# Two maxima, two crossings: the steps of a quantised feed-forward split over two stages

### Which function is being tuned?

```python
def fake_quant_weight(w, bits=8):
    qmax = 2.0 ** (bits - 1) - 1
    scale = jnp.max(jnp.abs(w)) / qmax          # one step for the whole matrix
    wq = jnp.clip(jnp.round(w / scale), -qmax - 1, qmax) * scale
    return wq
def qat_lora_linear(x, W, b, A, B):
    return x @ fake_quant_weight(W).T + b + 2.0 * (x @ A.T) @ B.T
x = x + tanh(g_xattn[0]) * attention0(layernorm(x), ctx, Wq, Wkv, Wout, mask)   # 16 heads
h = gelu(qat_lora_linear(layernorm(x), W_fc, b_fc, A_fc, B_fc))                # 256 -> 1024
x = x + tanh(g_ffn[0]) * qat_lora_linear(h, W_proj, b_proj, A_proj, B_proj)     # 1024 -> 256
x = x + tanh(g_xattn[1]) * attention1(layernorm(x), ctx, Wq1, Wkv1)
x = x + tanh(g_ffn[1]) * experts(layernorm(x), routing, w1, w2)                # 16 experts, 64 tokens each
```

### What does the change do?

The crossing is split: the first matrix's maximum (one column) crosses and gives its steps in the attention's loop, ahead of other VectorE work there. The second matrix's maximum is taken in that loop in two halves, and its crossing and steps come inside the feed-forward. Both integer conversions run in two halves with a signal for each. `output(f)` runs six blocks behind `hidden(f)` instead of three. The second block of splits on GpSimd is 2 ahead of the second matrix, 2 behind it and 1 later, where it was 0, 8 and 1. Both blocks of the second layer norm's tokens are normalised behind the attention. The numbers of fillers change, PSUM banks are exchanged, and one probability copy goes from ScalarE to VectorE.

```diff
-        COPY_ACT = (1, 3, 5, 7)
-        RB = (4, 5, 0, 1)
-        WARMUP = 9
+        COPY_ACT = (1, 3, 7)
+        RB = (4, 5, 0, 7)
+        WARMUP = 15
...
+        def pe_maxima_as_rows(pe, i, to):
+            for j, col in enumerate(((0,), (1, 2))[i]):
+                pe.wait_ge(absmax, col + 1)
+                last = pe.transpose(bank(to)[0:1, j * P:j * P + P], wmx[:, col:col + 1], ident[:, :])
+            last.then_inc(absmax_rows, 1)
+        def dve_row_maximum(dve, i, to):
+            dve.wait_ge(absmax_rows, i + 1)
+            dve.tensor_reduce(wtop[0:1, i:i + 1], bank(to)[0:1, 0:P + i * P], AX.X, ALU.max).then_inc(row_max, 1)
+        def pe_maximum_spread(pe, i, to):
+            pe.wait_ge(row_max, i + 1)
+            pe.matmul(bank(to)[:, 2 * P:2 * P + 1], ones[0:1, 0:P], wtop[0:1, i:i + 1], start=True, stop=True).then_inc(max_spread, 1)
+        STEP = 4
+        def dve_steps(dve, i, to):
+            col = bank(to)[:, 2 * P:2 * P + 1]
+            dve.wait_ge(max_spread, i + 1)
+            dve.tensor_scalar(wsc[:, 0, i:i + 1], col, 1.0 / 127.0, None, ALU.mult).then_inc(step_size, 1)
+            dve.tensor_scalar(wsc[:, 2, i:i + 1], col, 0.5 / 127.0, None, ALU.mult).then_inc(step_size, 1)
+            dve.wait_ge(step_size, STEP * i + 2)
+            dve.reciprocal(wsc[:, 1, i:i + 1], wsc[:, 0, i:i + 1]).then_inc(step_size, 1)
+            dve.reciprocal(wsc[:, 2, i:i + 1], wsc[:, 2, i:i + 1]).then_inc(step_size, 1)
...
+        def pool_integers(pool, w, to, which, i, scaled, ready):
+            pool.tensor_scalar(w, w, wsc[:, 1, which:which + 1], ROUND, ALU.mult, ALU.add).then_inc(scaled, 1)
+            pool.wait_ge(scaled, i + 1)
+            pool.tensor_scalar(to, w, -ROUND, 1.0, ALU.add, ALU.mult).then_inc(ready, 1)
...
-            pool.wait_ge(step_size, 2)
-            pool.tensor_scalar(wfc, wfc, wsc[:, 1, 0:1], ROUND, ALU.mult, ALU.add).then_inc(fc_scaled, 1)
-            pool.wait_ge(fc_scaled, 1)
-            pool.tensor_scalar(fc_int, wfc.rearrange("p (k f) -> p k f", k=KT), -ROUND, 1.0, ALU.add, ALU.mult).then_inc(fc_ready, 1)
+            pool.wait_ge(step_size, 3)
+            for i in range(2):
+                pool_integers(pool, wfc.rearrange("p (k f) -> p k f", k=KT)[:, :, i * FF // 2:(i + 1) * FF // 2],
+                              fc_int[:, :, i * FF // 2:(i + 1) * FF // 2], 0, i, fc_scaled, fc_ready)
...
-                    keep_busy(pe, 2 + c % 2, 4)
+                    keep_busy(pe, 2 + c % 2, 4 if c < 4 else 8)
...
                 if c == 4:
                     weighted(1)
                     inverse_spread(1)
-                    pe_maxima_as_rows(pe, bank(1)[0:2, 0:P])
+                    pe.wait_ge(s_masked, 6 * HC)
+                    pe_maxima_as_rows(pe, 0, 1)
                 if c == 5:
                     pe.wait_ge(ones_set, 1)
-                    pe_maxima_spread(pe, bank(1)[:, P:P + 2])
+                    pe_maximum_spread(pe, 0, 1)
                 if c == 6:
                     pe.wait_ge(ld_attn1, 16)
+                    projected(0)
                     inverse_spread(2)
-                    weighted(2)
-                    projected(0)
-            pe.wait_ge(x_attn0, 1)
+            weighted(2)
             inverse_spread(3)
             weighted(3)
+            pe.wait_ge(step_size, STEP)
             projected(1)
...
             for c in range(CHUNKS):
                 if c + 2 < CHUNKS:
                     masked(c + 2)
+                if c == 5:
+                    dve_row_maximum(dve, 0, 1)
+                if c == 6:
+                    dve_steps(dve, 0, 1)
                 if c % 2 == 1:
                     inverse(c // 2)
...
+                if c in (3, 5):
+                    normalised(c // 2 - 1)
                 if c == 3:
-                    normalised(0)
                     dve.wait_ge(ld_pj, 16)
-                    greatest(dve, 1, wpj)
-                if c == 5:
-                    dve_row_maxima(dve, bank(1)[0:2, 0:P])
-                if c == 6:
-                    dve_steps(dve, bank(1)[:, P:P + 2])
-                if c == 7:
-                    dve.wait_ge(gates_ready, 2)
-                    added(0)
-                    dve.wait_ge(x_attn0, 1)
-                    dve_block_stats(dve, 1, 0)
-                if c == 5:
-                    normalised(1)
+                    greatest(dve, 1, wpj[:, 0:FT * P])
+                    greatest(dve, 2, wpj[:, FT * P:])
+            dve.wait_ge(gates_ready, 2)
+            added(0)
+            dve.wait_ge(x_attn0, 1)
+            dve_block_stats(dve, 1, 0)
             normalised(2)
-            dve.wait_ge(att_ready, 3)
-            dve_block_normed(dve, 1, 0)
             normalised(3)
             added(1)
...
             dve_block_stats(dve, 1, 1)
-            dve_block_normed(dve, 1, 1)
+            dve.wait_ge(att_ready, NPAIR)
+            for n in range(NT):
+                dve_block_normed(dve, 1, n)
...
             for f in range(FT):
+                if f == 1:
+                    dve_row_maximum(dve, 1, 2)
+                if f == 2:
+                    dve_steps(dve, 1, 2)
+                    dve.tensor_scalar(wsc[:, 3, 0:1], bank(2)[:, 2 * P:2 * P + 1], scal[:, 2:3], 1.0 / 127.0, ALU.mult, ALU.mult).then_inc(gate_step, 1)
...
-        SPLIT = (0, 0, 8, 9, KT * E)
+        SPLIT = (0, 2, 4, 5, KT * E)
...
-            pool.tensor_scalar(wpj, wpj, wsc[:, 1, 1:2], ROUND, ALU.mult, ALU.add).then_inc(pj_scaled, 1)
-            pool.wait_ge(pj_scaled, 1)
-            pool.tensor_scalar(pj_int, wpj.rearrange("p (f d) -> p f d", f=FT), -ROUND, 1.0, ALU.add, ALU.mult).then_inc(pj_ready, 1)
+            pool.wait_ge(step_size, STEP + 3)
+            for i in range(2):
+                pool_integers(pool, wpj.rearrange("p (f d) -> p f d", f=FT)[:, i * FT // 2:(i + 1) * FT // 2],
+                              pj_int[:, i * FT // 2:(i + 1) * FT // 2], 1, i, pj_scaled, pj_ready)
...
             for f in range(3):
                 hidden_lora(f)
+            pe_maxima_as_rows(pe, 1, 2)
+            keep_busy(pe, 3, 8)
             for f in range(3, FT):
                 hidden(f)
                 hidden_lora(f)
-                output(f - 3)
-                if f == 6:
+                if f == 3:
+                    pe_maximum_spread(pe, 1, 2)
+                if f <= 5:
+                    keep_busy(pe, 3, 4)
+                if f == 5:
                     lora_hidden((0, 1, 2, 3))
-            for f in range(FT - 3, FT):
+                if f > 5:
+                    output(f - 6)
+            for f in range(FT - 6, FT):
                 output(f)
...
-                if f == 1:
-                    act.wait_ge(step_size, 2)
+                if f == 4:
+                    act.wait_ge(step_size, STEP + 3)
                      act.wait_ge(ld_lora_b, 16 * 2)
...
-            keep_busy(pe, 7, 6)
+            keep_busy(pe, 7, 3)
```

More of the change, by code:

```diff
@@ L51, in build @@
         nmax, esum, rsum = sb("nmax", [P, 2, HC]), sb("esum", [P, NT, H]), sb("rsum", [P, NT, H])
-        wmx, wtop, wsc = sb("wmx", [P, 2]), sb("wtop", [2, 3]), sb("wsc", [P, 4, 2])
+        wmx, wtop, wsc = sb("wmx", [P, 3]), sb("wtop", [1, 2]), sb("wsc", [P, 4, 2])
         nm1, ri1 = sb("nm1", [P, NT]), sb("ri1", [P, NT])
@@ L456, in projected @@
             def projected(n):
-                if n == 0:
-                    pe.wait_ge(step_size, 1)
                 for m in range(KT):
                     pe.wait_ge(att_ready, KT * n + m + 1)
-                    last = pe.matmul(bank(1 + 5 * n)[:, 0:D], attT[:, m, n * P:n * P + P], wout0T[:, m, :],
+                    last = pe.matmul(bank(6 - 5 * n)[:, 0:D], attT[:, m, n * P:n * P + P], wout0T[:, m, :],
                                      start=(m == 0), stop=(m == KT - 1))
@@ L514, in _ @@
                     inverse_spread(1)
-                    pe_maxima_as_rows(pe, bank(1)[0:2, 0:P])
+                    pe.wait_ge(s_masked, 6 * HC)
+                    pe_maxima_as_rows(pe, 0, 1)
                 if c == 5:
                     pe.wait_ge(ones_set, 1)
-                    pe_maxima_spread(pe, bank(1)[:, P:P + 2])
+                    pe_maximum_spread(pe, 0, 1)
                 if c == 6:
                     pe.wait_ge(ld_attn1, 16)
+                    projected(0)
                     inverse_spread(2)
-                    weighted(2)
-                    projected(0)
-            pe.wait_ge(x_attn0, 1)
+            weighted(2)
             inverse_spread(3)
             weighted(3)
+            pe.wait_ge(step_size, STEP)
             projected(1)
-            project(2, 0, wk1, ctxT, C).then_inc(k1_mm, 1)
+            project(5, 0, wk1, ctxT, C).then_inc(k1_mm, 1)
             for k in range(KT):
@@ L568, in added @@
                 dve.wait_ge(wo_mm, n + 1)
-                dve.scalar_tensor_tensor(out=xs[:, n, :], in0=bank(1 + 5 * n)[:, 0:D],
+                dve.scalar_tensor_tensor(out=xs[:, n, :], in0=bank(6 - 5 * n)[:, 0:D],
```

(14 more changed lines are left out.)

### What did one profiled run look like?

How to read it: one execution, slowest core, us unless ns; L and a number is a source line. 1 busy time by engine, 2 the same in 40 slices (tenths; PEclk the granted TensorE clock), 3 DMA queues, 4 the chain that set the end, 5 groups by cost and what they waited for, 6 DMA issues and landing times.

```text
span 157.7 us, 4227 instructions; the slowest of 8 cores (151.4 to 157.7 us)
## 1 busy us (share of the span) xinstructions
PE 137.4 (87%) x1718; PEld 100.2 (64%) x1719; DVE 57.1 (36%) x223; ACT 72.8 (46%) x267; POOL 84.5 (54%) x78
## 2 busy tenths in 40 slices
PE   6499795786889985989987899898999999999991
PEld 2184453665557774878752699585677776868650
DVE  0634899444346372542158695010001010101012
ACT  3025998542387353145000168819172827365410
POOL 3641661092799999207999960999807910000000
PEclk9959997589999999598558999999999999999999
DMA  4999999999999999999940019999999995000001
GB/s 114 211 311 315 323 354 337 357 324 353 341 337 355 341 339 349 351 326 351 324 154 0 4 10 303 347 318 314 328 320 345 341 345 247 4 0 4 0 0 67
DMA packets 6276, 38.90 MB, mean 247 GB/s; under 512 B 721, under 2 KB 994, under 8 KB 1906
## 3 DMA queue, kind: packets, MB, share of 16 engines
q1 hardware_dynamic: 6258, 38.64, 73.4%
HBM read 38.38 MB, written 0.26 MB: 245 GB/s over the span
## 4 chain that ended last, share of the span: by engine, by line
PE 56%; POOL 16%; DVE 10%; ACT 8%; issue 4%; DMA 4%; DVEq 0%; SPq 0%; POOLq 0%
PE ps L1211 18%; PE ps L1195 15%; POOL ring L732 9%; ACT ring L631 5%; PE ps L344 5%; DMA ring<-attn_w 4%; PE ps L1220 2%; PE ps L1174 2%; PE ps L496 2%; DVE region L1011 2%; POOL ring L406 2%; POOL ring L742 2%; PE ps L1117 2%; DVE region L1009 2%; POOL ring L740 1%
## 5 line engine op out<-in xcount | busy, mean ns | idle before, releaser
L732 POOL TENSOR_TENSOR ring<-ring 128x1024 bf16<-128x1024 f32 x32 | 59.6, 1898 | 11.1 <-DMA ring<-experts 10.8
L1316 ACT ACTIVATE region<-ps,rest_sb 128x64 f32<-128x64 f32 x128 | 27.3, 357 | 6.8 <-PE ps L1195 6.7
L1211 PE MATMUL ps<-ring,region 128*64 128x256 f32 x256 | 29.6, 382 | 0.5 <-issue 0.5
L1195 PEld LDWEIGHTS ps<-region,ring 128*128 128x128 bf16 x768 | 23.5, 98 | 4.4 <-issue 4.3
L1195 PE MATMUL ps<-region,ring 128*128 128x64 bf16 x768 | 24.9, 193 | 1.3 <-issue 1.3
L1211 PEld LDWEIGHTS ps<-ring,region 128*64 128x64 f32 x256 | 17.8, 137 | 10.6 <-issue 2.1
L1288 DVE SCALAR_TENSOR_TENSOR region<-ps,gsl,region 128x256 bf16<-128x256 f32 x8 | 3.9, 484 | 52.2 <-ACT region L1324 49.2
L344 PE MATMUL ps<-identb 128*128 128x128 bf16 x174 | 17.1, 243 | 0.0
L344 PEld LDWEIGHTS ps<-identb 128*128 128x128 bf16 x174 | 12.6, 109 | 1.9 <-issue 1.0
L631 ACT ACTIVATE ring<-ring,nmax 128x120 f32<-128x120 f32 x32 | 12.2, 387 | 1.8 <-DVE nmax L543 1.8
L1324 ACT ACTIVATE region<-ps,gsl 128x256 bf16<-128x256 f32 x8 | 3.8, 474 | 19.6 <-PE ps L1211 19.6
(11 more groups left out here) (231 smaller groups left out, 208.2 us busy)
## 6 DMA issues: line engine op xcount, KB each, us to landing
ring<-experts SPq DMA_DIRECT2D x32, 1024.0 KB, 24.1
ring<-ffn_w SPq DMA_DIRECT2D x2, 512.0 KB, 7.7
ring<-ffn_w SPq DMA_DIRECT2D x1, 1024.0 KB, 11.4
region<-attn_w SPq DMA_DIRECT2D x1, 1024.0 KB, 14.4
ring<-attn_w SPq DMA_DIRECT2D x2, 376.0 KB, 6.7
rest_sb<-rest SPq DMA_DIRECT2D x1, 294.5 KB, 9.9
xs<-x SPq DMA_DIRECT2D x1, 256.0 KB, 3.3
ring<-attn_w SPq DMA_DIRECT2D x1, 256.0 KB, 6.8
```

What stands on the lines that cost most here:

```text
L732: pool.tensor_tensor(w1b[s][:, k, :, 0], w1[s][:, k, :], w1b[s][:, k, :, 1], ALU.subtract).then_inc(w1_ready, 1)
L1195: last = pe.matmul(bank(e % 4)[:, j * CAP:j * CAP + CAP], w1b[s][:, k, j * P:j * P + P, t], xg[:, k, i, e, :], start=(k == 0 and (t, i) == ...
L1211: last = pe.matmul(bank(4 + r % 2)[CAP * i:CAP * i + CAP, 0:D], h[e % 4][:, j, :], w2[e % SLOTS][:, j, :], start=(j == 0), stop=(j == EF - ...
L1316: last = act.activation(h[e % 4][:, j, :], bank(e % 4)[:, j * CAP:j * CAP + CAP], ACT.Gelu_apprx_tanh, bias=b1T[:, e, j:j + 1])
```

### How fast was the old version?

| what | us |
|---|---|
| median of 3 runs (lowest to highest) | 158.74 (158.51 to 160.16) |
| the profiled execution: its time; span of its slowest core | 159.76; 157.7 |
| spans of the eight cores | 151.4 to 157.7 |
| busy: TensorE, VectorE, ScalarE, GpSimd | 137.4, 57.1, 72.8, 84.5 |
| chain that ended last: TensorE, GpSimd, VectorE, ScalarE | 56%, 16%, 10%, 8% |

### What happened to the run time?

Run time went up by 6.9%.

The changed kernel takes 170.84 us (median of 4 runs, 169.16 to 171.14), the kernel before 159.45 us beside it: a ratio of 1.069, with a 95% interval of 1.049 to 1.090. It is slower by 11 us. The forecast was 155.4 us.

The account below looks back on a forecast made before the run. The front was taken as bound by a chain through all engines, later by GpSimd alone; 1.5 - 0.5 + 1.5 + 0.7 + 0.2 = 3.4 us gained gave 155.4 us, range 153.6 to 157.6 us.

Parts of the forecast that it names:

- the expert stage, in which TensorE is busy nearly throughout, carries it to the end: Expert stage: the 3.4 us gained ahead of it were to last to the kernel's end.
- The other side: Feed-forward: second matrix's steps queue, output stalls some 3 us, fillers add 2 us: about 161 us; slower by over 1%: 0.07.
- 1.5 us at the feed-forward's start: Front: the first matrix's own crossing and token normalisation outside the attention's VectorE queue were to gain 1.5 us.
- 0.7 us from the warm-up: First projections: additional warm-up was to keep the clock on cores that lost it, gaining 0.7 us.
- the larger fillers: Attention loop: fillers cost about 0.4 us of TensorE, to be given back where clock 0.50 was granted at 26 to 29 us.
- 1.5 us at the reciprocal root: Second layer norm: only four splits left ahead of the root were to gain 1.5 us (61.0 against 59.45 us).
- 0.5 us for the feed-forward: Feed-forward: 0.5 us charged for the later second matrix, with six of eight output steps behind the loop.
- 0.2 us from fewer fillers in the routing: Routing: three fillers fewer were to gain 0.2 us.
- The sum of 3.4 us: Whole kernel: 1.5 - 0.5 + 1.5 + 0.7 + 0.2 = 3.4 us gained, carried through the expert stage to the end.

Follow-up runs that it names:

- the one with the splits moved back: The changed kernel with SPLIT = (0, 4, 8, 9, 32) instead of (0, 2, 4, 5, 32), as many splits ahead of the routing as before: 157.42 us, ratio 0.985.

### Why was the prediction wrong?

**The main cause.** One VectorE instruction of 0.33 us, a plain float32 multiplication of 16x256 numbers from SBUF to SBUF that the change does not touch, was held up while GpSimd worked through its splits of the experts' matrices without a gap: on most cores to the end of the split in progress, and on one core of the traced execution (on one to three of each execution, by their spans) to the end of the whole run. The change moved four of these splits, of 1.86 us each, from ahead of the second layer norm to behind the routing's start. Before, GpSimd did 11 of them in a row, was done at 92.8 us on one core, and the multiplication came at 94.9 us, while GpSimd waited for data. After, the next data had landed by the time they were wanted, and it did 23 in a row, from 67.0 to 109.6 us; the multiplication, due at 91.1 us, ended on that core at 109.7 us, 18.7 us later. The experts' second matmuls need VectorE's next result, so TensorE stood still for 14.6 us, and the kernel's time is that of its slowest core. Moving the four splits in the kernel before, and nothing else, gave 172.2 us (ratio 1.077); with that multiplication given to ScalarE the changed kernel took 156.16 us (0.974); with a pause of 0.2 us in GpSimd's run at the right moment it took 156.35 us (0.975); with the multiplication on VectorE in the form that also sums it took 156.08 us (0.975).

Point by point:

- *The step that failed: "the expert stage, in which TensorE is busy nearly throughout, carries it to the end".* In the experts' first microseconds TensorE depends on VectorE's sums of gates, and these stand in the queue behind the bias multiplication. I had priced the splits only where they were on the chain (1.5 us saved at the reciprocal root) and took them as free in the routing, since GpSimd was off the chain there. Their price there was a neighbour's wait: 18 us on one core of eight.
- *The other side, as forecast, was about 161 us through an output that stalls some 3 us behind the second matrix's late integers.* That did not happen: TensorE waited 0.22 to 0.23 us ahead of the output's bias row, on all eight cores. The loss came from a mechanism that the forecast did not name.
- *The sign that was overlooked.* The same hold-up stood in the profile of the kernel before, at the very root that the splits delay. VectorE's last step ahead of that root, the plain add and multiply `vpe` of 128x2 numbers from SBUF to SBUF, takes 0.17 us when GpSimd is idle. Before the change it took 0.33 to 1.97 us on seven of the eight cores and ended there 0.02 to 0.03 us behind the last of GpSimd's eight splits. Core 3 of the kernel before:

```profile
42.67 14.85 POOL L732 TENSOR_TENSOR ring<-ring 128x1024 bf16<-128x1024 f32 x8
...
55.58 1.96 DVE L261 TENSOR_SCALAR vpe<-mv 128x2 f32<-128x2 f32 x1
```

  The forecast was read from the slowest core, the one core on which this step took 0.17 us. In the changed kernel it takes 0.17 us on every core.
- *1.5 us at the feed-forward's start, and 0.7 us from the warm-up.* The last block's normalisation starts 3.3 us earlier in the mean of the cores (38.8 to 35.5 us), more than the 2.2 us of both terms. The granted clock of the first projections (9 to 13 us) was 1.00 on five cores before and 0.62 to 0.76 on three, and 1.00 on all eight after. On the five cores with the full clock before, the normalisation starts 2.8 us earlier, and on the three others 4.2 us; so most of the gain is not the warm-up's, though no run separates the two. At 26 to 29 us the granted clock was 0.50 to 1.00 before and is 0.50 to 1.00 after, so the larger fillers did not give back what I expected there.
- *1.5 us at the reciprocal root, less 0.5 us for the feed-forward.* From the normalisation to VectorE's first step that needs the root it takes 20.8 us before and 20.6 us after: 0.3 us gained, where I had 1.0 us. With the four splits moved alone, in the kernel before, it took 19.9 us: they are worth about 1.0 us and not 1.5, and the new feed-forward costs about 0.7 us and not 0.5. The 1.5 us were the wait for the root on the slowest core; on the seven others VectorE waited there 0.44 us or less, since, held up in `vpe`, it came late itself.
- *0.2 us from fewer fillers in the routing.* It takes 29.2 us before and after, from that step to the experts' first matmul.
- *The sum of 3.4 us* was met at the experts' first matmul: 3.6 us ahead (88.9 to 85.3 us). That is luck in part, since the front gave 1.1 us more than forecast, and the root, feed-forward and routing 0.9 us less. With the multiplication out of the way, the ratio is 0.974 to 0.975, and the forecast's 155.4 us over the 159.45 us measured for the kernel before is 0.975. This agreement is luck in part, too: the mean of the seven unhindered cores needs 67.3 us from the first expert matmul to the end, and the eight before needed 65.6 us, so 1.7 us are given back, while the slowest core gains more than the mean, since the cores now reach the experts within 1.9 us of one another and not 3.6 us.
- *Where the 1.7 us go* is known in part. The changed kernel has one new stop of TensorE, always at the same instruction: behind the 15th of the fourth expert's 48 matmuls, where the kernel waits for nothing. Core 3, first of the kernel before, then of the changed kernel:

```profile
93.82 1.56 PE L1195 MATMUL ps<-region,ring 128*128 128x64 bf16 x48
```

```profile
92.06 0.60 PE L1216 MATMUL ps<-region,ring 128*128 128x64 bf16 x15
94.33 1.48 PE L1216 MATMUL ps<-region,ring 128*128 128x64 bf16 x33 [1.67 <-issue]
```

  On the seven unhindered cores the stop lasts 0.64 to 2.40 us, 1.6 us in the mean. Since other stops without a releaser are shorter than before, all of them together grow from 1.4 to 2.3 us, which is 0.9 of the 1.7 us. The stop stands at this instruction on every core of the changed kernel and of its four variants (0.64 to 3.86 us), the one with the splits moved back among them, and on no core of the kernel before or of that kernel with late splits. So it comes with the rest of the change and not with the splits; what causes it is open. Cores 3 and 4 were also granted less clock there: TensorE was busy for 6.00 of the 6 us from 92 to 98 us before, and for 4.33 and 3.60 us after, at a granted clock of 0.74 and 0.76 in place of 1.00.

What the runs say of the mechanism: the plain form needs something that GpSimd's split holds, the form with the sum does not. The Trainium skill states this in "SBUF — State Buffer", section "Who interferes with whom": a VectorE copy, cast or `tensor_scalar` from SBUF to SBUF, but not the form that also writes out its accumulator, can use a second pair of SBUF ports that it shares with GpSimd, and whichever engine has the pair keeps it for its whole instruction. With the multiplication in the form that also sums it took 0.46 us on all eight cores, which agrees on the form. By that section the wait would be one GpSimd instruction; six cores of the changed kernel agree with that, since they ended 24.24 to 24.25 us into GpSimd's run, just behind its thirteenth split (24.10 to 24.13 us where the pause followed it), but another, core 5, missed that boundary and took the next, and core 6, the slowest, was shut out over ten splits. There the measurement decides: a row of GpSimd instructions with no gap can hold the other engine off to the row's end. Why a core takes its turn or misses it was not found. Core 5 started 24.08 us into the run and core 6 24.09 us, and they needed 2.0 and 18.7 us; in the kernel before with its four splits moved late, cores that started 22.31 and 22.41 us into the run had their turn at the next boundary, and the one at 22.37 us did not.

### What carries over to other kernels?

Before work is moved from one place of GpSimd's queue to another, list what VectorE does there from SBUF to SBUF with one source, and see whether GpSimd will still have a gap at that time: being off the critical path makes its work free for itself, not for VectorE. The sign can stand in the profile of the kernel before, as `vpe` with 1.96 us did, on cores other than the slowest. Look at the maximum of an instruction over all cores, not at its mean or at one core: here seven cores of eight showed a delay of only 0.3 to 1.7 us. The cure is cheap, by moving the one instruction to ScalarE, by another form, or by a short wait that gives VectorE its turn.

### What did the runs show of the hardware that was not expected?

- A VectorE instruction of 0.33 us lasted 18.7 us (and 20.4 us in the kernel before with late splits), and ended both times 0.14 us after GpSimd's last split of the run.
- It happens to some cores and some executions only, with the same program. By their spans it was 7 of 32 cores in each of the two kernels in which the run covers the multiplication, and in every one of their eight executions at least one core, which is why the kernel is slow each time. One execution of each was traced, and each trace has one such core.
- The form of the instruction decides it: started 24.08 us into GpSimd's run, the plain form lasted 2.02 us and the form that also sums 0.46 us.
- A VectorE instruction as small as 128x2 numbers is held up in the same way: 0.33 to 1.97 us in place of 0.17 us on seven cores of the kernel before.
- GpSimd hardly notices: its 23 splits took 42.67 us where the multiplication got in between, and 42.63 us on the core where it did not.
- VectorE instructions around it that read PSUM, such as the casts of 128x512 (L1060), took 0.68 to 0.69 us within GpSimd's run, on the stalled core too.
